# Separate bank for the last two key blocks of the last group, a five-instruction gate chain and another order of the steps, in a transformer block on eight cores

**Profiler page.** The page is one execution under the profiler, slowest core; times in us unless marked ns, Lnnn a source line. Parts: engine busy times, 40 slices in busy tenths (PEclk is TensorE's granted clock), DMA queues, the critical chain, the costliest instruction groups (busy, mean ns, idle before and its releaser), DMA issues.

```text
span 133.6 us, 2730 instructions; the slowest of 8 cores (122.6 to 133.6 us)
## 1 busy us (share of the span) xinstructions
PE 125.5 (94%) x916; PEld 72.4 (54%) x916; DVE 101.6 (76%) x346; ACT 75.6 (57%) x113; POOL 49.3 (37%) x85
## 2 busy tenths in 40 slices
PE   0894999989999999999999999999999999999897
PEld 0663578554875463536363554544455573587585
DVE  5769796979996988989998879798876003755772
ACT  4472336459786684656565543956497798420220
POOL 7050400699765651175890220215152151304000
PEclk9999988888888888888888888888888888888888
DMA  1799746589958680000000000000000000000202
GB/s 39 185 267 311 242 126 189 165 207 281 156 160 191 187 210 7 0 5 5 0 0 0 5 0 0 0 5 2 0 0 5 0 0 0 5 0 0 79 0 79
DMA packets 10806, 10.40 MB, mean 78 GB/s; under 512 B 1450, under 2 KB 9386, under 8 KB 10794
## 3 DMA queue, kind: packets, MB, share of 16 engines
q1 hardware_dynamic: 10794, 10.24, 29.5%
HBM read 4.99 MB, written 0.52 MB: 41 GB/s over the span
## 4 chain that ended last, share of the span: by engine, by line
PE 83%; DVE 5%; DMA 4%; ACT 3%; issue 2%; POOL 1%; SPq 1%
PE ps_o L1121 17%; PE ps_x L1074 15%; PE ps_t L1103 15%; PE ps_t L1042 6%; PE ps_x L1175 5%; PE ps_x L1056 5%; DMA xs<-x 4%; PE ps_t L1183 3%; PE ps_x L1146 2%; PE ps_t L1044 2%; PE ps_t L1175 2%; PE ps_x L1130 2%; PE ps_t L1014 2%; PE ps_t L1056 2%; ACT qs L658 2%
## 5 line engine op out<-in xcount | busy, mean ns | idle before, releaser
L651 ACT ACTIVATE probs<-ps_t 128x1024 f32<-128x1024 f32 (+3 forms) x48 | 37.9, 811 | 19.5 <-PE ps_t L1103 17.7
L794 DVE CUSTOM_DVE_ANT_0 masked_scores<-ps_x,mask_b 128x256 bf16<-128x256 f32 (+1 forms) x58 | 29.6, 549 | 4.3 <-PE ps_x L1074 3.8
L1074 PE MATMUL ps_x<-ks,qs 109*128 109x512 bf16 (+1 forms) x90 | 29.6, 392 | 0.6 <-ACT stage L631 0.4
L558 POOL TENSOR_SCALAR_AFFINE_SELECT probs<-probs 128x256 f32<-128x256 f32 x32 | 13.3, 416 | 39.2 <-ACT probs L651 39.1
L1121 PE MATMUL ps_o<-probs,v 128*17 128x256 f32 (+3 forms) x384 | 27.0, 371 | 0.0
L1103 PE MATMUL ps_t<-qs,ks 109*128 109x256 bf16 (+3 forms) x192 | 26.3, 272 | 0.0
L799 DVE TENSOR_REDUCE mpart<-ps_x 128x1 f32<-128x512 f32 x32 | 21.1, 686 | 3.2 <-PE ps_x L1074 2.7
L1103 PEld LDWEIGHTS ps_t<-qs,ks 109*128 109x128 bf16 x192 | 17.0, 106 | 9.7 <-issue 6.0
L1074 PEld LDWEIGHTS ps_x<-ks,qs 109*128 109x128 bf16 x90 | 8.1, 103 | 13.1 <-issue 4.5
L1121 PEld LDWEIGHTS ps_o<-probs,v 128*17 128x17 f32 x384 | 7.5, 98 | 11.5 <-issue 6.6
L496 POOL TENSOR_SCALAR ln_ve<-ln_mv_ 128x1 f32<-128x1 f32 (+1 forms) x6 | 1.4, 229 | 22.8 <-DVE ln_mv_ L729 22.8
(11 more groups left out here) (160 smaller groups left out, 186.8 us busy)
## 6 DMA issues: line engine op xcount, KB each, us to landing
ks<-parts SPq DMA_DIRECT2D x12, 128.0 KB, 2.4
ks<-parts SPq DMA_DIRECT2D x6, 256.0 KB, 3.5
xs<-x SPq DMA_DIRECT2D x4, 256.0 KB, 6.3
wmt<-wmod_t SPq DMA_DIRECT2D x2, 512.0 KB, 8.0
qs<-parts SPq DMA_DIRECT2D x12, 64.0 KB, 3.9
qs<-parts SPq DMA_DIRECT2D x6, 128.0 KB, 3.2
wm<-wgates SPq DMA_DIRECT2D x1, 512.0 KB, 8.3
wse<-wse_t SPq DMA_DIRECT2D x1, 512.0 KB, 5.9
```

Of the source, the lines that this page charges most:

```text
L558: pool.affine_select(out=pr, in_=pr, compare_op=ALU.is_ge, fill=0.0, base=1, pattern=[[0, HG], [2, OT]], channel_multiplier=-1).then_inc(m ...
L651: act.activation(probs[u % NP_BUF][:, :, 0:width], ps_t[u % 2][:, :, 0:width], ACT.Exp, scale=SCORE_SCALE).then_inc(exp_done, 1)
L794: ins = dve.tensor_tensor_reduce(out=masked_scores[:, n % NMASKED, h * keys:(h + 1) * keys], in0=bank[:, h * keys:(h + 1) * keys], in1=mas ...
L1074: mm = pe.matmul(bank[:, h * keys:(h + 1) * keys], qs[:, c, hs.start + h, mt, q0:q0 + P], ks[:, key0 // CK, hs.start + h, mt, key0 % CK:ke ...
```

**Starting point.**

| what | us |
|---|---|
| median of 3 runs | 135.95 (135.71 to 136.17) |
| the profiled execution: its own time | 135.3 |
| the profiled execution: span of the slowest core (core 5) | 133.6 |
| its spans on cores 0 to 3 | 123.9, 123.7, 125.7, 123.7 |
| its spans on cores 4 to 7 | 133.4, 133.6, 125.1, 122.6 |
| TensorE matmul busy on core 5 | 125.5 (94%) |
| VectorE busy on core 5 | 101.6 (76%) |
| ScalarE busy on core 5 | 75.6 (57%) |
| GpSimd busy on core 5 | 49.3 (37%) |

**Task.**

```python
mod = (silu(c) @ wmod).reshape(4, 6, 1, 256)
sa, ca, ga, sb, cb, gb = [mod[:, i] for i in range(6)]        # ga, gb: floor of 0.25 on their size
h = layernorm(x) * (1 + ca) + sa
q, k, v = heads(h @ Wq.T + bq), heads(h @ Wk.T + bk), heads(h @ Wv.T + bv)   # 16 heads of 16
attn = softmax(where(causal, q @ k.T, -inf) / sqrt(256))
x = x + ga * ((attn @ v) @ Wo.T + bo)
h = layernorm(x) * (1 + cb) + sb
scores = softmax(h @ W_gate)                 # 7 columns
w = top_k(scores, 2); w = w / w.sum()        # both choices go through the same W_expert
x = x + gb * (h @ W_shared.T + w.sum() * (h @ W_expert.T) + bias)
```

**Modification.** The last group's last two units (46 and 47), whose keys only the second 128 queries of the chunk see, are accumulated in a bank of their own ("weigh 47" now does both). ScalarE copies ps_o to ot after unit 45, VectorE adds the second bank to the second half of ot ("sum"), and the last turn is done in two halves. The gate chain of a block goes from seven VectorE instructions to five: the maximum is taken of the exponentials, and two tensor_tensor_reduce instructions do the scaling and the sum. The list ORDER is another one throughout. Cut to its core:

```diff
+LAST_G = GROUPS - 1
+ENDED = max(u for u in range(NU) if UNITS[u][3] < P)
...
 ORDER = """
-    silu, srow, spread, copy 0 1 3, tails, krow 0, qrow 0, stats 0, norm 0 0, fill 0, fill 1, modc 0, bvb,
-    h 0 1, h 0 0, copy 0 1 2, qk 0 1, qk 0 0, stats 1, part 0 1 1, part 0 1 2, rstd 0 0, part 0 0 1, norm 0 1,
-    qk 0 2, copy 0 1 4, v 0 0, h 1 0, rstd 0 1, qk 0 3, h 1 1, gbc, part 0 0 2, part 0 2 1, qk 1 0, part 0 3 1,
-    krow 1, fill 2, krow 2, krow 3, part 0 3 2, qk 1 3, copy 0 1 5, copy 0 1 0, drop, score 0 1 0, score 0 0 0,
...
+    tails, silu, krow 0, spread, krow 1, rstd 0 0, stats 0, qrow 0, krow 2, srow, fill 0, qrow 1, norm 0 0,
+    fill 1, copy 0 1 2, modc 0, rstd 0 1, h 0 0, h 0 1, copy 0 1 3, stats 1, part 0 1 1, part 0 1 2, part 0 0 1,
+    qk 0 1, qk 0 0, part 0 0 2, copy 0 1 4, norm 0 1, qk 0 2, copy 0 1 5, qk 0 3, copy 0 0 1, gbc, h 1 1,
+    part 0 2 1, modc 1, krow 3, h 1 0, part 0 2 2, drop, v 0 0, qk 1 0, part 0 3 1, score 0 1 0, score 0 1 1,
...
-attend 45, weigh 42, gate 1, gtop 0, turn 1 1, copy 1 1 1, gtop 1,
-attend 46, weigh 43,
-attend 47, out 0, weigh 44, base 0, weigh 45, out 1, base 1, weigh 46, weigh 47, fill 3, on 3 0, turn 1 2,
-    on 2 0, turn 1 3, rows 2, on 2 1, on 3 1, out 2, stats2 2, rows 3, wo 2 1, aggr2 2, stats2 3, aggr2 3,
-    finish 0, wo 3 1, norm 1 2, ffn 0 1, finish 1, ffn 1 1, norm 1 3, h2 2 0, h2 2 1, bias 2, h2 3 0, h2 3 1,
-    ffn 2 0, ffn 3 0, rstd 1 2, gsoft 2, bias 3, gate 2, gate 3, out 3, base 2, ffn 2 1, gtop 2 3, finish 2,
-    fill 4, ffn 3 1, base 3, finish 3, fill 5, gsoft 3, fill 6, fill 7, rstd 1 3
+attend 44, gate 1, base 1, weigh 41, copy 1 1 0,
+attend 45, weigh 42, turn 1 2, gsoft 1,
+attend 46, copy 1 1 1, weigh 43,
+attend 47, rstd 1 2, on 2 0, weigh 44, copy 1 1 3, sum, weigh 45, out 0, weigh 47, turn 1 3 0, gtop 0, rows 2,
+    out 1, on 2 1, turn 1 3 1, fill 3, out 2, on 3 0, wo 2 1, stats2 2, on 3 1, aggr2 2, gtop 1, stats2 3,
+    aggr2 3, rows 3, norm 1 2, finish 0, norm 1 3, wo 3 1, ffn 0 1, out 3, h2 2 0, h2 2 1, finish 1, ffn 1 1,
+    h2 3 0, h2 3 1, ffn 2 0, rstd 1 3, gate 2, gsoft 2, bias 2, bias 3, ffn 3 0, base 2, gate 3, ffn 2 1,
+    fill 4, gtop 2, ffn 3 1, gsoft 3, fill 5, fill 6, gtop 3, finish 2, base 3, finish 3, fill 7
 """
...
             def group_out(g):
-                act.wait_ge(pv_done, LAST_UNIT[g] + 1)
+                act.wait_ge(pv_done, (ENDED if g == LAST_G else LAST_UNIT[g]) + 1)
...
+            def add_ends():
+                tile_wait(dve, ("weigh", NU - 1))
+                dve.wait_ge(po_evac, GROUPS)
+                both = ot[:, LAST_G % 2, P:CQ]
+                dve.tensor_tensor(both, bank_of(("weigh", NU - 1))[:, P:CQ], both, ALU.add).then_inc(tile_dve, 1)
...
+            def gate_top(i):
+                top, scores = top8[:, i, 0:2], score[:, i, 0:2]
+                dve.wait_ge(g_step[i], 2)
+                dve.max(top8[:, i, :], lexp[:, i, :]).then_inc(g_step[i], 1)
+                dve.reciprocal(lrec[:, i:i + 1], lsum[:, i:i + 1]).then_inc(g_step[i], 1)
+                dve.wait_ge(g_step[i], 4)
+                dve.tensor_tensor_reduce(out=scores, in0=top, in1=lrec[:, i:i + 1].to_broadcast([P, 2]), scale=1.0,
+                                         scalar=0.0, op0=ALU.mult, op1=ALU.add, accum_out=tsum[:, i:i + 1]
+                                         ).then_inc(g_step[i], 1)
+                dve.wait_ge(g_step[i], 5)
+                dve.reciprocal(trec[:, i:i + 1], tsum[:, i:i + 1]).then_inc(g_step[i], 1)
+                dve.wait_ge(g_step[i], 6)
+                dve.tensor_tensor_reduce(out=wtop[:, i, :], in0=scores, in1=trec[:, i:i + 1].to_broadcast([P, 2]),
+                                         scale=1.0, scalar=0.0, op0=ALU.mult, op1=ALU.add,
+                                         accum_out=wsum[:, i:i + 1]).then_inc(g_step[i], 1)
...
+            def weigh_ends():
+                bank = claim(("weigh", NU - 1))
+                pe.wait_ge(exp_done, NU)
+                pe.wait_ge(mask_done, masked_before(NU - 1))
+                for u in range(ENDED + 1, NU):
+                    c, t, j, first, width, masked = UNITS[u]
+                    for h in range(HG):
+                        mm = pe.matmul(bank[32 * h:32 * h + DH + 1, first:CQ], v[:, j, HG * t + h, :],
+                                       probs[u % NP_BUF][:, h, 0:width], start=(u == ENDED + 1), stop=(u == NU - 1))
+                mm.then_inc(tile_mm, 1)
...
-            def turn(c, t):
-                bank = claim(("turn", c, t))
+            def turn(c, t, *half):
+                bank = claim(("turn", c, t, *half))
                 g = group(c, t)
+                first, n = (half[0], 1) if half else (0, CI)
                 pe.wait_ge(po_evac, g + 1)
-                for i in range(CI):
-                    mm = pe.transpose(bank[:, i * P:(i + 1) * P], ot[:, g % 2, i * P:(i + 1) * P], ident[:, :])
+                if first:
+                    taken(pe, ("weigh", NU - 1))
+                for i in range(n):
+                    at = (first + i) * P
+                    mm = pe.transpose(bank[:, i * P:(i + 1) * P], ot[:, g % 2, at:at + P], ident[:, :])
                 mm.then_inc(tile_mm, 1)
```

More of the change, by code:

```diff
@@ L121 @@
 ORDER = """
-    silu, srow, spread, copy 0 1 3, tails, krow 0, qrow 0, stats 0, norm 0 0, fill 0, fill 1, modc 0, bvb,
-    h 0 1, h 0 0, copy 0 1 2, qk 0 1, qk 0 0, stats 1, part 0 1 1, part 0 1 2, rstd 0 0, part 0 0 1, norm 0 1,
-    qk 0 2, copy 0 1 4, v 0 0, h 1 0, rstd 0 1, qk 0 3, h 1 1, gbc, part 0 0 2, part 0 2 1, qk 1 0, part 0 3 1,
-    krow 1, fill 2, krow 2, krow 3, part 0 3 2, qk 1 3, copy 0 1 5, copy 0 1 0, drop, score 0 1 0, score 0 0 0,
-    copy 0 0 1, score 0 1 1, qk 1 1, score 0 1 2, score 0 1 3, score 0 0 1, qrow 1, score 0 1 4, qk 1 2,
@@ L127 @@
[L127 to L176, removed]
-attend 39,
[L178 to L181, removed]
@@ new lines @@
+    fill 1, copy 0 1 2, modc 0, rstd 0 1, h 0 0, h 0 1, copy 0 1 3, stats 1, part 0 1 1, part 0 1 2, part 0 0 1,
+    qk 0 1, qk 0 0, part 0 0 2, copy 0 1 4, norm 0 1, qk 0 2, copy 0 1 5, qk 0 3, copy 0 0 1, gbc, h 1 1,
+    part 0 2 1, modc 1, krow 3, h 1 0, part 0 2 2, drop, v 0 0, qk 1 0, part 0 3 1, score 0 1 0, score 0 1 1,
+    copy 0 1 0, score 0 1 2, qk 1 1, score 0 0 0, score 0 0 1, score 0 1 3, score 0 0 2, part 1 0 1, part 1 1 1,
+    score 0 0 3, qk 1 2, score 0 1 4, score 0 0 4, part 0 3 2, v 0 1, copy 0 0 2, fill 2, part 1 2 1,
@@ new lines @@
+    score 0 1 5, score 0 0 5, split 0 1 0, split 0 1 1, v 1 0, qk 1 3, split 0 0 0, split 0 0 1, m 0 0, bvb,
+    m 0 1, split 0 1 2, split 0 0 2, v 1 1, split 0 0 3, part 1 0 2, split 0 1 3, split 0 1 4, split 0 0 4,
+    score 0 2 0, part 1 3 1, copy 0 2 2,
+attend 0, score 0 2 1,
+attend 1, score 0 2 2, score 0 3 0, part 1 2 2,
+attend 2, score 0 3 1, copy 0 1 1, score 0 2 3, part 1 3 2, weigh 0,
+attend 3,
+attend 4, part 1 1 2, score 0 2 4,
+attend 5, score 0 2 5, weigh 1, split 0 2 0, score 0 3 2, split 0 2 1, weigh 2, weigh 3, split 0 2 2,
+    score 0 3 3, score 0 3 4,
@@ new lines @@
+attend 6, score 0 3 5, split 0 2 3, split 0 3 0, copy 0 0 4, bvo, weigh 4, split 0 3 1, weigh 5, split 0 2 4,
+    scale 0, copy 0 0 5, turn 0 0, split 0 3 2, m 0 2,
+attend 7, split 0 3 3, split 0 3 4, weigh 6, score 1 0 0, score 1 0 1,
+attend 8, score 1 0 2, score 1 0 3, m 0 3, weigh 7, score 1 0 4,
+attend 9, copy 0 0 0, score 1 0 5,
+attend 10, score 1 0 6, score 1 0 7, weigh 8,
+attend 11, score 1 0 8,
+attend 12, score 1 0 9, score 1 0 10, weigh 9, scale 1, score 1 0 11, weigh 10, score 1 0 12,
@@ new lines @@
+attend 13, copy 0 0 3, score 1 0 13, turn 0 1, split 1 0 0, weigh 11,
+attend 14,
+attend 15, split 1 0 1, score 1 1 0, split 1 0 2, weigh 12, split 1 0 3, on 0 0, score 1 1 1, weigh 13,
+    split 1 0 4, late, on 1 0, copy 0 3 5, score 1 2 0, score 1 1 2, copy 0 2 3, m 1 0, weigh 14, score 1 1 3,
+    weigh 15, score 1 1 4, scale 2,
+attend 16, score 1 1 5, wo 0 0,
+attend 17, copy 0 2 0, score 1 1 6, score 1 1 7,
+attend 18, score 1 1 8, weigh 16, copy 0 3 0, turn 0 2, turn 0 3, weigh 17, score 1 1 9,
@@ new lines @@
+attend 19, score 1 1 10, score 1 2 1, weigh 18, copy 0 2 5, score 1 1 11, wo 1 0,
+attend 20, score 1 1 12, on 0 1, copy 0 3 2,
+attend 21, score 1 1 13, split 1 1 0, split 1 1 1, split 1 1 2, split 1 1 3, weigh 19,
+attend 22, wo 0 1, score 1 2 2, split 1 1 4, score 1 2 3,
+attend 23, weigh 20, copy 0 3 4, copy 0 3 1, copy 0 2 4, score 1 2 4, stats2 0, m 1 1, rstd 1 0, aggr2 0,
+    weigh 21, norm 1 0, weigh 22, copy 0 2 1, score 1 2 5, weigh 23,
+attend 24, score 1 2 6, copy 0 3 3, score 1 2 7, copy 1 0 0,
@@ new lines @@
+attend 25, score 1 2 8, score 1 2 9, weigh 24,
+attend 26, score 1 2 10, score 1 3 0,
+attend 27, weigh 25, copy 1 1 2, score 1 2 11, copy 1 0 1,
+attend 28, score 1 2 12, score 1 2 13, split 1 2 0,
+attend 29, weigh 26, copy 1 0 3, bias 0, score 1 3 1, split 1 2 1, split 1 2 2, h2 0 0,
```

(75 more changed lines are left out.)

1 line of the change is left out of this document (removed).

**Predicted.** The prediction took core 5 at clock 0.81, with TensorE full in the middle, as the bound, leaving start and tail to count. Sum: 135.95 - 0.6 (tail) + 0.1 (gate) - 0.3 (start) = 135.15 us, range 133.4 to 136.6.

**Outcome.**

| what | before | changed |
|---|---|---|
| median, first series (4 executions each) | 136.06 us (135.71 to 137.08) | 131.41 us (126.23 to 136.62) |
| median, second series | 135.33 us (125.70 to 137.35), 23 executions | 126.52 us (125.90 to 136.38), 12 executions |
| executions in which no core stays at a clock of 0.81, all series | 14 of 45 | 12 of 16 |
| span of a core at clock 1.000, median | 122.3 us | 122.9 us |
| span of a core at clock 0.81 from about 20 us on, median | 133.55 us | 134.5 us |

The two rows of spans are of the second series, but for the changed kernel at 0.81 (the first series, 8 cores; the second has six more, median 134.2).

What follows compares the result with a forecast made beforehand.

Steps and rivals of the forecast that it cites:

- The gate chain: Gate of the last blocks: four dependent steps a block, two blocks in turn, 2.1 us against 1.63; net +0.1 us.
- what ends last is core 5 at a granted clock of 0.81: Opening step: core 5 ends last, TensorE is full in its middle, so only the start and the tail count.
- the start: Ahead of the first statistics: key rows filled earlier, where VectorE waits for data; 0.3 us less, the least certain term.
- The tail of the last group: Last turn: copy made during the last masking, second half's transpose near 108.75 instead of 109.40; 0.6 us less.
- the strongest way to a slower time: Start: row fillings hold back the first projection by 1.5 us, never won back; 136.7 us; 0.19 for slower by over 0.3%.
- The middle: Middle stretch on core 5: TensorE busy for all 10.00 us, its work unchanged, so the new order gains little.

**Why the prediction was wrong.**

The forecast was 135.15 us, 0.8 us less than before, with a range that ended at 133.4; measured were 131.41 us in the first series and 126.52 in the second, against 136.06 and 135.33.

**Main cause.** The time is that of the slowest core, and there are two levels of it: about 126 us when all eight cores keep TensorE's full clock in the long middle, about 136 us when a pair of cores goes to 0.81 at some 17 to 19 us and stays there. The kernel before took the first level in 14 of 45 executions, the changed one in 12 of 16. What moved the odds is the order of the first steps. With the whole change but the old start, 1 of 8 executions was at the first level, against 12 of 16; with the new tail alone, 5 of 12, where the kernel before beside it had 7 of 17; with the new start alone (old middle, tail and gate chain), 7 of 12, which by itself is too few to tell from the 14 of 45. Taken together: 19 of 28 with the new start, 20 of 65 with the old one (14 + 1 + 5 of 45 + 8 + 12), without the two kernels in which one early step was moved (4 of 6 and 6 of 6). No part of the gain is work saved: at clock 1.000 the changed kernel has a span of 122.9 us, 0.6 us more than the 122.3 before, and at 0.81 it has 134.2 to 134.5, 0.6 to 0.9 more than 133.55.

**The step that failed first** is the opening one: that "what ends last is core 5 at a granted clock of 0.81", taken as a fixed trait of the kernel. The table of cores already showed six of eight at 0.973 to 1.000 with spans of 122.6 to 125.7 us, 8 to 11 us shorter; the forecast should have asked what decides between them and given the other level a chance. A range from 133.4 to 136.6 us covered one level only. That the median of the first series fell outside it by 2 us and that of the second by 7 is a matter of how often each level was drawn.

At the level that the forecast was made for it had the direction wrong too: executions with cores at 0.81 took 136.5 us in the first series, against 136.06 before, and 136.1 us in the second, against 135.55, so some 0.5 us more and not 0.8 us less. There the start is the term that failed: 0.3 us were to be gained, and about 2 us are lost (below).

The Trainium skill, "TensorE: Matmul & The Clock Gate", section "Part 1: The HAM clock gate", describes a peak-current limit that takes a whole die to 13/16 (0.8125) of the clock once a third core of that die runs dense matmuls, and holds it while the load lasts. The level and the holding agree with the 0.81 to the end of the span here. The extent does not: in every execution with a lasting 0.81 it came in neighbouring pairs, and in most of them the other pair of the die kept its clock (cores 2 and 3, and 6 and 7, in the changed kernel's profiled execution). The measurement decides here.

**The tail of the last group** was to give 0.6 us through the second half of the last turn, and the gate chain was to take 0.1 us of it back. Together they gave 1.0 us and not 0.5, and the way was another. At full clock the new tail with its gate chain, alone, took the span from 122.3 to 121.3 us. But the second half's transpose starts 1.83 us behind the last masking, where the whole turn started 1.48 us behind it before. Earlier is the first half and what hangs on it: the feature transpose of block 2 comes 1.72 us behind the masking, not 2.69, and its projection and normalisation no longer queue behind block 3's. The second half is late because the new list puts block 2's feature transpose (110.02) ahead of it, though its addition ends at 109.31. The copy did not move under the last masking either, as the forecast had it: it starts 0.12 us after its end. ScalarE waits for the product of unit 45. The masking of that unit had ended at 106.78 us, but TensorE, without a gap, was still at earlier steps of its list and did the products of units 44 and 45 from 107.41 to 108.36 us.

**The gate chain** was to cost 0.1 us. From the start of the second block's minimum to VectorE's last instruction it took 119.96 - 117.03 = 2.93 us before and 120.29 - 117.79 = 2.50 us now: 0.4 us less. The chain of one block was taken as four steps of 0.26 us; measured from its maximum (117.86) to its last read (118.61 + 0.08) it is 0.83 us, with about 0.2 us from step to step. The two blocks one after the other took 1.58 us (117.86 to 119.44), not the 2.1 us forecast, against 1.63 us for the interleaved pair before; and the first block's was nearly over when the second's exponentials had come.

**The start** was to give 0.3 us and costs time at both clocks. The mechanism named as the way to a slower time did happen: the filling of key rows stands ahead of the copy for TensorE, and fillings ahead of the normalisation. The first query projection starts at 12.7 to 13.6 us on the eight cores before and at 14.26 to 14.68 us changed. On cores at full clock most of that is made up: the first exponential comes at 41.6 us and not 41.1, and with the new start alone the span is 0.4 us longer. On cores at 0.81 none of it is: the projection went from 12.87 to 14.67 us on the slowest core of either execution, the first exponential from 41.6 to 43.8. With the new start alone, cores at 0.81 took 135.2 us against 133.55, and the executions that have them 137.0 us; so what the forecast had as the strongest way to a slower time, 1.5 us that are never won back and 136.7 us, is what happened at that level. The 0.3 us were the term with the wrong sign. An effect of the start on the clock was not expected.

**The middle** was taken as unchanged on a core at 0.81, and there it is: 73.7 us before and 73.8 us now between first and last exponential. It grew by 1.0 us at full clock (64.8 to 65.8 us). One hole is plain in the changed kernel's waits (engine, line, waited for, total us, times, longest us):

```profile
DVE masked_scores L798 <- PE ps_x L1081: 3.0, 2, 2.7
```

In one place, up to 41.00 us, VectorE stands 2.7 us for scores, in a part where it is otherwise the engine without room. In the 35 to 45 us window it is busy 7.24 us, 9.90 before. But this hole lies ahead of the first exponential (41.6 us), and it is not the cause of the 1.0 us: with the new start alone VectorE has a hole of the same 2.7 us, and its exponentials take 64.6 us at full clock. With the new tail alone they take 65.0 to 65.1 us, and with the whole change but the old start 65.4 us. So the growth comes from the new order behind the start; which steps of it make it is open.

**What stays open.** Which trait of TensorE's early work decides. Putting one step back, so that TensorE begins at 3.98 us again with the rest of the new start kept, gave 6 of 6 executions without a lasting 0.81, at 127.8 us; so a late beginning is not needed. Moving only that step in the kernel before gave 4 of 6, at 124.7 us, which is few. Shown is that the order of the first steps moves the odds; the mechanism inside the chip is not. The counts are small, and executions may not be independent draws: of the seven at 126 us that the kernel before had in the second series, five stand in a row in the list of 23. The run with the old start also had four more steps ahead of the first exponential than the kernel before, so it is not the old start as it was.

**What to carry to other kernels.**

Ahead of any forecast, list span and clock of every core: where the cores of one program differ by 8%, the first question is which core will be the slowest and how often, and a change in the first 20 us can be worth more (10 us) than all that is saved in the rest (1 us). Compare such kernels core by core at equal clock, with enough executions to count the levels: four against four gave a ratio of 0.93, and 12 against 23 gave 0.999. Measured that way, the new tail on the old start and middle (121.3 us at full clock) and the moved filling of key rows alone (122.3 us, no core with the short fall) are each shorter than the whole change (122.9 us). In the median the new tail alone is not better, 134.99 us against 126.52, since its odds are those of the old start. The two together were not tried.
